# Media cross-attention as a closed loop: weights normalised before the product, values stationary, and the feed-forward reordered with it

## The diff under test

Media attention gets a body of its own, eight slots of one pair of groups, that is closed over the rounds: a slot holds the scores of pair k, the normalisation of pair k-1, the transposes of pair k-3 and the products of pair k-4, across units and rounds. The exponential also sums its row; DVE takes the reciprocal of the sums and POOL multiplies p by it before it is transposed. The products have v as the stationary operand (64 columns) and pT moving (128 columns), so they give the transposed output directly: the transposes of o, the column of ones and the division on DVE are gone. Scores have four PSUM banks to themselves, all other jobs the other four. The products with Wo and with W2 are made row by row. The feed-forward body has the hidden products of the next round beside the down products of this one. The media p has eight buffers instead of four.

```diff
+def media_slots():
+    pairs = [("media", u, b, 2 * i) for u in range(UNITS) for b in range(ROWS) for i in range(GROUPS // 2)]
...
+    for k in range(n // 2, n // 2 + n):
+        new, turned, done, shared = (pairs[i % n] for i in (k, k - 3, k - 4, k - 1))
+        out = done[1:3] + (done[3] // 2,)
+        slots.append((of(k - 4, ("oT2",) + out)
+                      + of(k - 3, *[("turn",) + turned[:3] + (turned[3] + i,) for i in range(2)])
+                      + of(k - 4, ("oT2_low",) + out),
+                      of(k, *[("scores",) + new[:3] + (new[3] + i,) for i in range(2)])
+                      + of(k - 1, ("share",) + shared)))
+def media_sides():
+    def part(u):
+        other = B_ if u == A_ else A_
+        values = (here if u == A_ else ahead)(*[("v2", other, j // 2, j % 2) for j in range(IC // 2)])
+        keys, queries = (ahead(*[(k, u, j) for j in range(IC // 2)]) for k in ("k2", "q2"))
+        return [(values[:1], ahead(("norm_q", u)) + keys[:3] + ahead(("scale_q", u))),
+                (values[1:2], ahead(("nT2", u)) + here(("wo", u, 0), ("half", u))),
+                (ahead(("nT2_low", u)) + values[2:3], ahead(("mrow", u)) + keys[3:] + queries[:2]),
+                (values[3:], queries[2:] + here(("wo", u, 1), ("end", u)))]
+    return part(A_) + part(B_)
+def media_body():
+    return [first + early + second + late for (first, second), (early, late) in zip(media_slots(), media_sides())]
...
 def steps_ff2(norms, pre):
...
+    if ("w1", A_, 0) in pre:
+        turns, lows = (ahead(*[(k, u) for u in range(UNITS)]) for k in ("nT2", "nT2_low"))
+        return (early + rest_a + turns + out_b + lows + half_b + ahead(*hidden2(A_)) + rest_b + ahead(*hidden2(B_)))
...
+        if index in (3, 5):
+            of_scores = [s for s in jobs if s[0] == "scores"]
+            others = [s for s in jobs if s[0] != "scores"]
+            self.bank = {s: i % QUAD for i, s in enumerate(of_scores)} | {s: QUAD + i % QUAD for i, s in enumerate(others)}
...
# TensorE
             def oT2(ph, it, s, bank):
                 u, b, j = s[1:]
-                pe.wait_ge(*after(ph, it, ("values", "media", u, b, 2 * j + 1), "normed"))
-                turn(s, ph.bank[s], [o[u][:, b * INNER + m * P:b * INNER + (m + 1) * P] for m in range(4 * j, 4 * j + 4)])
+                pe.wait_ge(*after(ph, it, ("turn", "media", u, b, 2 * j + 1), "copied"))
+                pe.wait_ge(*after(ph, it, ("v2", u, b, j), "copied"))
+                for i in range(QUAD):
+                    for side in range(2):
+                        to = bank[side * HD2:(side + 1) * HD2, i * P:(i + 1) * P]
+                        t = mm(to, v_view("media", u)[:, b, j * 8 + 2 * i + side, :], pT_ring[side][:, i * P:(i + 1) * P], True, True)
+                t.then_inc(sems[s[0], "mm"], 1)
# DVE
+            def share(ph, it, s, bank):
...
+                dve.wait_ge(*after(ph, it, ("scores", "media", u, b, g + 1), "exp"))
+                dve.reciprocal(rshare[:, i:i + 2, :], rsum[:, i:i + 2, :]).then_inc(sems[s[0], "rinv"], 1)
# ACT
+                    if s[1] == "media":
+                        t = act.activation(p[:, part], bank[:, part], ACT.Exp, bias=nmax[:, i, j:j + 1],
+                                           accum_out=rsum[:, i, j:j + 1])
# POOL
+            def share(ph, it, s, bank):
...
+                pool.wait_ge(*after(ph, it, s, "rinv"))
+                for n in range(2):
+                    p = p_of(ph, s[:4] + (s[4] + n,)).rearrange("q (h t) -> q h t", h=QUAD)
+                    t = pool.tensor_tensor(p, p, rshare[:, i + n, :].unsqueeze(2).broadcast_to([P, QUAD, P]), ALU.mult)
+                t.then_inc(sems[s[0], "done"], 1)
```

More of the change, by code:

```diff
@@ L63 @@
 P_RING = 4
+MEDIA_RING = 8
 PT_RING = 2
@@ L124, in attention @@
         slot = []
-        if i < len(groups) and groups[i][0] != "media":
+        if i < len(groups):
             slot += here(("scores",) + groups[i])
-        elif i < len(groups) and i % 2 == 0:
-            slot += here(("scores",) + groups[i], ("scores",) + groups[i + 1])
         if 0 <= i - SKEW_T < len(groups):
@@ L134, in attention, with of @@
     return slots
+def media_slots():
+    pairs = [("media", u, b, 2 * i) for u in range(UNITS) for b in range(ROWS) for i in range(GROUPS // 2)]
+    n = len(pairs)
+    def of(k, *steps):
+        return [(s, k // n) for s in steps]
+    slots = []
+    for k in range(n // 2, n // 2 + n):
[6 more added lines that the diff above has]
+                      + of(k - 1, ("share",) + shared)))
+    return slots
+def media_sides():
[10 more added lines that the diff above has]
+    return [first + early + second + late for (first, second), (early, late) in zip(media_slots(), media_sides())]
 def weave(slots, *sides):
@@ L165, in pre_attn2, with hidden2 @@
 def pre_attn2(u):
-    keys_and_values = [s for j in range(IC // 2) for s in (("k2", u, j), ("v2", u, j // 2, j % 2))]
-    return [("nT2", u), ("mrow", u)] + keys_and_values + [("q2", u, j) for j in range(IC // 2)]
+    return [s for slot in media_body() for s, early in slot if early and s[0] not in ("norm_q", "scale_q")]
 def pre_ff2(u):
-    return [("nT2", u)]
+    return [("nT2", u), ("nT2_low", u)] + hidden2(u) + [("nT2", B_), ("nT2_low", B_)] + hidden2(B_)
+def hidden2(u):
+    return [("w1", u, j) for j in range(F2C // 2)]
 def steps_memory(norms, pre):
@@ L230, in steps_mlp1 @@
                  (here(("end", A_), ("end", B_)), 2 * h, 2 * h + 1),
-                 (ahead(*pre[:2]), 2 * h, 2 * h),
-                 (ahead(*pre[2:]), 2 * h, 2 * h + 1),
-                 (ahead(*norms[3:]), 2 * h + 1, 2 * h + 1))
+                 (ahead(*norms[3:]), 2 * h, 2 * h),
+                 (ahead(*pre[:cut]), 2 * h, 2 * h),
+                 (ahead(*pre[cut:]), 2 * h + 1, 2 * h + 1))
 def steps_attn2(norms, pre):
-    def low(u):
-        return here(*[("oT2_low", u, b, j) for b in range(ROWS) for j in range(2)])
@@ L240, in steps_attn2 @@
[L240 to L256, removed]
@@ L259, in steps_ff2 @@
-def steps_ff2(norms, pre):
[L260 to L268, removed]
+    slots = media_body()
+    if ("scores", "media", A_, 0, 0) in pre:
+        return [s for slot in slots for s in slot]
@@ new lines, in steps_attn2 @@
+    of_this = [[s for s in slot if not s[1]] for slot in slots]
+    n = len(of_this)
+    norm_a, scale_a, norm_b, scale_b = ahead(*norms)
+    (turn_a, low_a, *hidden_a), (turn_b, low_b, *hidden_b) = (ahead(*pre[u * len(pre) // 2:(u + 1) * len(pre) // 2]) for u in range(UNITS))
+    for at, more in ((1, [norm_a, norm_b]), (2, [scale_a, scale_b]), (4, [turn_a, turn_b]),
+                     (5, [low_a, low_b] + hidden_a[:2]), (6, hidden_a[2:3])):
+        of_this[at] = of_this[at] + more
+    of_this[-1] = of_this[-1][:-2] + hidden_a[3:] + of_this[-1][-2:] + hidden_b
@@ new lines, in steps_attn2 @@
+    return [s for slot in of_this for s in slot]
+def steps_ff2(norms, pre):
+    (out_a, half_a, rest_a), (out_b, half_b, rest_b) = (
+        (here(("w2", u, 0)), here(("half", u)), here(("w2", u, 1), ("end", u))) for u in range(UNITS))
+    early = ahead(*norms[0::2]) + out_a + ahead(*norms[1::2]) + half_a
+    if ("w1", A_, 0) in pre:
+        turns, lows = (ahead(*[(k, u) for u in range(UNITS)]) for k in ("nT2", "nT2_low"))
+        return (early + rest_a + turns + out_b + lows + half_b + ahead(*hidden2(A_)) + rest_b + ahead(*hidden2(B_)))
+    first, second = (pre.index(("q2", u, 0)) if pre else 0 for u in range(UNITS))
+    third = (first + second) // 2
+    return (early + ahead(*pre[:first]) + rest_a + ahead(*pre[first:third]) + out_b + half_b + ahead(*pre[third:second])
+            + rest_b + ahead(*pre[second:]))
@@ L340, in __init__ @@
         self.bank = {s: i % BANKS for i, s in enumerate(jobs)}
+        if index in (3, 5):
+            of_scores = [s for s in jobs if s[0] == "scores"]
+            others = [s for s in jobs if s[0] != "scores"]
+            self.bank = {s: i % QUAD for i, s in enumerate(of_scores)} | {s: QUAD + i % QUAD for i, s in enumerate(others)}
+        if index in (4, 6):
+            outs = [s for s in jobs if s[0] == "w2"]
+            others = [s for s in jobs if s[0] != "w2"]
+            self.bank = {s: i % QUAD for i, s in enumerate(others)} | {s: QUAD + i % QUAD for i, s in enumerate(outs)}
     def count(self, step, event, it):
@@ L346, in count, with emptied @@
         return it * self.of_kind[kind] + (before + self.place[step] + 1)
+    def emptied(self, step):
+        if step[0] in ("wo", "w2") and step[2] == 0:
+            step = ("half", step[1])
+        elif step[0] in LAST:
+            step = ("end", step[1])
+        return step, EMPTIED[step[0]]
     def earlier(self, step, n):
@@ L376, in between @@
     if ph.index in (3, 5):
[L379 to L384, removed]
+        first = steps.index((old, ITERS - 1, ("down", A_))) if ph.index == 3 else 0
         at = steps.index((ph, 0, ("q2", A_, 0)))
```

(121 more changed lines are left out.)

19 lines of the change are left out of this document (9 added, 10 removed), and 2 rows, old and new, of the table EVENTS.

## What the kernel has to compute

```python
def layer(x, media, media_mask, ...):          # 16 heads of 64, INNER = 1024, feed-forward 1024
    q = layernorm(x, ln_q_g, ln_q_b) @ Wq * scale
    k, v = jnp.split(media @ Wkv, 2, axis=-1)
    q, k, v = (split_heads(q), split_heads(k), split_heads(v))
    sim = jnp.einsum('bhid,bhjd->bhij', q, k)
    sim = jnp.where(media_mask[:, None, None, :], sim, neg_inf)
    attn = jax.nn.softmax(sim, axis=-1)
    out = jnp.einsum('bhij,bhjd->bhid', attn, v)
    out = out.transpose(0, 2, 1, 3).reshape(x.shape[0], x.shape[1], INNER)
    x = x + jnp.tanh(attn_gate) * (out @ Wo)
    h = jax.nn.gelu(layernorm(x, ln_ff_g, ln_ff_b) @ W1, approximate=False) @ W2
    return x + jnp.tanh(ff_gate) * h
```

## Baseline

| | |
|---|---|
| median of three runs | 1692.62 us |
| profiled execution's own time | 1686.46 us |
| its span | 1684.4 us |
| TensorE matmul busy | 1552.4 us (92%) |
| TensorE weight load busy | 1339.0 us (79%) |
| VectorE (DVE) busy | 967.5 us (57%) |
| ScalarE (ACT) busy | 668.8 us (40%) |
| GpSimd (POOL) busy | 246.7 us (15%) |
| mean granted TensorE clock | 0.968 of full |

### Profiler output for the unedited kernel

One profiled execution on the slowest core, in us unless ns is written; L12 is line 12 of the kernel. 1 busy time (PEld: TensorE's weight loads), 2 busy tenths in 40 slices (PEclk: granted clock), 3 DMA queues, 4 the chain that ended last, 5 costly groups with the idle time before them and its releaser, 6 DMA issues.

```text
span 1684.4 us, 31094 instructions
## 1 busy us (share of the span) xinstructions
PE 1552.4 (92%) x11106; PEld 1339.0 (79%) x11106; DVE 967.5 (57%) x2163; ACT 668.8 (40%) x1773; POOL 246.7 (15%) x346
## 2 busy tenths in 40 slices
PE   5879899899899899999889999998999999899899
PEld 4747677667667679999778878887988878788799
DVE  2646655646646675676274646564655555647554
ACT  1314334434424462222454444443336353535332
POOL 0134324324324300000000000000100000000010
PEclk9989999999999889999999999999999999999999
DMA  3203000000000020000100000002000000000000
GB/s 144 69 13 107 4 1 3 3 0 3 3 0 1 1 82 1 0 0 1 53 5 4 3 3 3 1 1 82 0 33 25 4 3 3 3 0 1 1 25 26
DMA packets 13224, 30.20 MB, mean 18 GB/s; under 512 B 2400, under 2 KB 8800, under 8 KB 12512
## 3 DMA queue, kind: packets, MB, share of 16 engines
q1 hardware_dynamic: 13152, 29.23, 4.9%
HBM read 27.13 MB, written 2.10 MB: 17 GB/s over the span
## 4 chain that ended last, share of the span: by engine, by line
PE 77%; DVE 10%; issue 6%; ACT 3%; POOL 2%; DMA 0%; DVEq 0%; SPq 0%; ACTq 0%; POOLq 0%
PE bank L774 69%; PE bank L787 8%; DVE nmax L1258 2%; DVE pT L1157 2%; DVE stats L1187 1%; ACT p L1472 1%; DVE xn L1233 1%; POOL kbd L1652 1%; DVE xn L1237 1%; POOL rstd L1619 1%; DVE o_rounded L1342 0%; ACT hT L1423 0%; DVE aggr L1192 0%; DVE xn L1235 0%; DMA p<-in_media 0%
## 5 line engine op out<-in xcount | busy, mean ns | idle before, releaser
L1472 ACT ACTIVATE p<-bank,nmax 128x128 f32<-128x128 f32 x1024 | 285.4, 375 | 394.3 <-DVE nmax L1258 393.9
L774 PE MATMUL bank<-v,pT 128*128 128x65 f32 (+2 forms) x2048 | 258.1, 263 | 46.1 <-issue 25.0
L774 PEld LDWEIGHTS bank<-v,pT 128*128 128x128 f32 x2048 | 252.3, 194 | 54.0 <-issue 42.3
L1258 DVE TENSOR_REDUCE nmax<-bank 128x4 f32<-128x512 f32 x256 | 170.1, 686 | 161.7 <-PE bank L774 161.4
L774 PE MATMUL bank<-w_ff_rounded,hT_rounded 128*128 128x256 f32 x944 | 218.4, 287 | 0.8 <-DVE kbd L1320 0.8
L774 PE MATMUL bank<-kbd,hT 64*128 64x128 f32 (+1 forms) x1280 | 205.1, 342 | 5.0 <-ACT hT L1423 3.9
L787 PEld LDWEIGHTS bank<-consts,p 128*128 128x128 f32 x1040 | 125.4, 143 | 100.4 <-issue 79.5
L774 PE MATMUL bank<-xT_rounded,w_ff_rounded 128*128 128x256 f32 x864 | 196.8, 286 | 4.5 <-issue 3.0
L1157 DVE COPY pT<-bank 128x512 f32<-128x512 f32 x256 | 174.6, 682 | 34.8 <-PE bank L787 34.3
L774 PE MATMUL bank<-xn_rounded,w_ff_rounded 128*128 128x256 f32 x608 | 172.9, 284 | 0.0
L787 PE MATMUL bank<-consts,p 128*128 128x128 f32 x1040 | 161.6, 278 | 7.5 <-ACT p L1432 5.0
(11 more groups left out here) (147 smaller groups left out, 2798.8 us busy)
## 6 DMA issues: line engine op xcount, KB each, us to landing
ctxT<-in_ctxT SPq DMA_DIRECT2D x32, 128.0 KB, 2.4
w_ff<-in_w1b SPq DMA_DIRECT2D x6, 640.0 KB, 6.6
w_att<-in_w2a SPq DMA_DIRECT2D x1, 3072.0 KB, 10.6
w_att<-in_w3a SPq DMA_DIRECT2D x1, 3072.0 KB, 10.3
w_att<-in_w1a SPq DMA_DIRECT2D x1, 2432.0 KB, 12.3
hT<-in_xT SPq DMA_DIRECT2D x8, 256.0 KB, 3.1
o<-in_x SPq DMA_DIRECT2D x8, 256.0 KB, 3.1
w_ff<-in_w2b SPq DMA_DIRECT2D x1, 2048.0 KB, 7.4
```

Of the source, the lines that this page charges most:

```text
L774: return pe.matmul(dst, lhsT, rhs, start=first, stop=last)
L1258: dve.tensor_reduce(nmax[:, ph.place[s] % P_RING, :], bank[:, :].rearrange("p (h t) -> p h t", h=QUAD), AX_X, ALU.max, negate=True).then_i ...
L1472: t = act.activation(p_ring[i % P_RING][:, part], bank[:, part], ACT.Exp, bias=nmax[:, i % P_RING, j:j + 1])
```

## Timing with the edit

The kernel after the change takes 1576.8 us, the median of four runs (1575.05 to 1590.8), against 1693.59 us before, measured beside them. The span of the profiled execution fell from 1684.4 to 1574.5 us, by 110.

What follows compares the result with a forecast made beforehand. TensorE was taken to set the time in the two media-attention stages; 28 (transposes of o) + 8 (products) + 23 (idle in loops) + 12 (passages) = 71 us off about 1,691 gave 1,620 us, range 1,588 to 1,660.

Steps and rivals of the forecast that it cites:

- the overlap of the two column halves: Media-attention products: left and right column halves would overlap somewhat on TensorE, as row halves of the scores seem to; 8 us gained.
- Products: Eight products of a pair, turned to 64 stationary and 128 moving columns: no longer than before, 8 us gained if halves overlap.
- Transposes of o: Media attention on TensorE: one group of four transposes per pair of head groups falls away, 64 groups, about 28 us.
- Idle time: TensorE's idle time in the media-attention stages: 23 of 33 us go in the loops, 12 of 30 at the passages.
- the passages: The four ways into and out of the two media-attention stages: 12 of TensorE's 30 us idle there go.
- the longer chain: POOL's two multiplies a pair and ACT's accumulator reads lengthen the chain in media attention; the lag of three pairs hides it.
- The 10 us of new waits in each round: Rival: four banks for everything but scores and bunched DVE work delay TensorE in eight rounds; 1,700 us, slower by over 1%: 0.04.

## Looking back

### Why the prediction was wrong: the column halves run beside each other

The change saved 117 us where 71 were forecast, and one term makes most of the difference: the overlap of the two column halves, which the prediction named and made too small. The turned products have 64 stationary columns each, and the left and the right half of the array stream at the same time. In the trace after, records of the two halves start 6 or 7 ns apart, and the next such couple 109 ns after the one before. With all products sent to the left half, so that half of the result stays unwritten, and nothing else changed, the kernel took 1621.7 us instead of 1576.8: the overlap is worth 45 us. The forecast was 1,620 us and counted 8 us for it.

The Trainium skill, TensorEngine Tiling (Array Packing), section Key Properties, says that different tiles of the array can run weight loads and matmuls in parallel, and its section Performance Considerations names column tiling for at most 64 stationary columns. The trace agrees, with the 6 to 7 ns between the halves.

Point by point:

- **Products, forecast 8 us, measured 45 to 49.** This step failed: the overlap alone is worth 45 us, and TensorE's time in the products fell by 49, from 114 to 66 us. The mechanism was in the prediction, its size came from two wrong readings. First, a line of eight records was taken for the eight products of a pair; an f32 product is two records, so it was four, and a pair cost 1.68 us; after the change it takes 1.02. Second, whether halves overlap was read off the scores, which use row halves, from one line of 16 records in 1.42 us. That line stood behind a stall. Here is the kernel before, the same work in two rounds:

```profile
888.56 1.05 PE L774 MATMUL bank<-kbd,hT 64*128 64x128 f32 x16
889.54 0.65 PE L787 MATMUL bank<-consts,p 128*128 128x128 f32 x4
...
926.52 1.91 PE L774 MATMUL bank<-w_att,ctxT 128*128 128x512 f32 x2
928.36 0.61 PE L774 MATMUL bank<-kbd,share 64*128 64x512 bf16 x2
...
932.43 1.02 PE L774 MATMUL bank<-w_att,ctxT 128*128 128x512 f32 x2
933.29 0.60 PE L787 MATMUL bank<-consts,p 128*128 128x128 f32 x4
```

  The two records of values took 1.84 us at 926.52 and 0.86 at 932.43; in between the clock came back: from 926.3 to 929.6 us the granted clock was at its lower level, 1.2 GHz, and from 929.7 us at 2.4. The stall was 2.8 us of idle time at 921.7 us. Even in the line that was read the records start in couples, 3 to 7 ns apart; only the couples are 207 ns apart until 929.7 us, and 109 from there on. At full clock 16 records of scores took 0.98 us, 0.061 each, against 0.109 for a transpose of as many columns: two at a time. With that and the right count the sum would have been 16 records in about 1 us instead of 1.68, 0.7 us for each of 64 pairs, 45 us, and the whole forecast 37 us lower, 1,583 us.

- **Transposes of o, forecast 28 us: right, near enough.** The prediction named 0.49 us for four and 64 times that, which is 31 and not 28. They took 30 us of TensorE's time before. Putting four for each pair back in front of the products, without the copy, made the span 20 us longer (25 by the medians of four runs).

- **Idle time, forecast 23 us in the rounds and 12 at the passages: 24 in all.** From 815 us of the span on, TensorE was idle for 66 us before and 42 after. How that is shared depends on where a stretch is cut. Cut at the first and the last media product of each layer, the rounds went from 36 to 18 us and all the rest from 30 to 24. Here are the sums, rounds before and after, then the rest before and after; length less PE is what was idle:

```profile
sum 585.90, PE 549.58 PEld 486.27 DVE 347.96 ACT 267.82 POOL 19.31; mean PE 274.79 PEld 243.14 DVE 173.98 ACT 133.91 POOL 9.65
sum 489.30, PE 470.85 PEld 392.78 DVE 286.79 ACT 299.69 POOL 136.82; mean PE 235.43 PEld 196.39 DVE 143.39 ACT 149.84 POOL 68.41
...
sum 283.50, PE 253.38 PEld 242.62 DVE 143.00 ACT 114.20 POOL 20.75; mean PE 84.46 PEld 80.87 DVE 47.67 ACT 38.07 POOL 6.92
sum 270.20, PE 246.58 PEld 233.56 DVE 146.83 ACT 114.62 POOL 27.08; mean PE 82.19 PEld 77.85 DVE 48.94 ACT 38.21 POOL 9.03
```

  The rounds came near their forecast. None of TensorE's waits in the steady rounds is for POOL, so the longer chain through it doesn't reach TensorE; the slot on DVE in which norm, keys and copies are bunched makes it wait 0.3 to 0.4 us twice a round. The 10 us of new waits in each round that were named as the way to a slower kernel did not come. What idle time the rounds keep lies mostly in the end of the last one, 6 to 7 us in each layer, mainly in waits of 1.9 and 2.7 us for DVE's copies to pT. The passages gave half of what was forecast: the way into the first attention and the last feed-forward gained 4 to 5 us each, and the way from the first layer's last product to the second layer's first one lost 2. There, from the first feed-forward into the second attention, 12 us of 60 are idle (1175 to 1235 us); the longest single wait, 3.8 us, is for DVE's last addition to x.

- **The clock, not in the sum.** In the rounds of the media stages before, the granted clock fell to its lower level now and then, 2 to 5 us after the beginning of a long stall (at 926.3 us after the one at 921.7, at 1004.8 after one of 2.8 us at 1002.1); its mean over the stages was 0.98 and 0.99. In the steady rounds after it was 1.00. By 0.02 and 0.01 of 280 us each that is an estimated 8 us. The closed loop with the old products, copied and transposed as before, took 1642.8 us, so all but the form of the product is worth 50 us, where 35 were forecast. Idle time gives 26 of its 43 us of span; in the rest, the same transposes of p take 5 us less, and the keys and values 8, of which some 2 are only records that fall before 830 us. The clock is one reason for that; how much of it is the order of the neighbours was not separated.

So the sum was 41 us too low on the products and 11 too high on idle time; that it missed the clock as well, by an estimated 8 us, nearly made up for the second error, which is luck.

The two parts add up: 50 us for the loop without the turned product and 66 us for the turned product, which by itself is 45 us of overlap and 20 to 25 us of transposes.

### What to carry to other kernels

If one operand of a product is at most half the array wide, make it the stationary one, write neighbours alternately to the two halves, and count two for the time of one; here that saved 45 us, and the transpose of the result that fell away another 20 to 25. It paid because the longer moving side cost nothing: a record with 128 columns moving over 64 stationary ones took 109 ns, one with 64 moving over 128 stationary ones 112. Alternate in the code: with four products of one half and then four of the other a pair of head groups took 1.51 us instead of 1.02. Before a row of the timeline is used as a price, check how many records a matmul leaves and the granted clock where the row stands; a row from behind a stall can hide the very overlap that it should show.

### What was not expected of the hardware

- An f32 product with 128 moving columns is two records, 109 ns apart at full clock where no other half runs beside it; an f32 transpose of 128 columns is one.
- In and out of a stretch of half-array products the distances are longer: about 154 to 160 ns after the first record or couple, 203 ns ahead of the transposes that follow and about 165 behind the first of these, where 109 is the rule; from full-width products to transposes it was 112 ns. The Trainium skill, TensorEngine Tiling (Array Packing), section Key Properties, says that a change of the tiling mode drains the engine; these distances fit that.
- Added work does not show in full: 34 us of transposes made the span 20 us longer, since idle time fell by 8 and other work by a few us.
- The read of the accumulator behind an exponential lasts 0.216 us but puts the exponentials only 0.095 us further apart.
